# Fused attention and FFN kernel: a new order of the steady steps, with K in its own bank and variances in a score buffer

**Profile.** The page is one execution under the profiler, slowest core; times in us unless marked ns, Lnnn a source line. Parts: engine busy times, 40 slices in busy tenths (PEclk is TensorE's granted clock), DMA queues, the critical chain, the costliest instruction groups (busy, mean ns, idle before and its releaser), DMA issues.

```text
span 564.4 us, 9808 instructions; the slowest of 8 cores (560.2 to 564.4 us)
## 1 busy us (share of the span) xinstructions
PE 461.6 (82%) x2546; PEld 202.2 (36%) x2546; DVE 411.5 (73%) x661; ACT 377.4 (67%) x542; POOL 366.1 (65%) x422
## 2 busy tenths in 40 slices
PE   0668777877789899889999899989999996797573
PEld 0223333333334334344444344434444442333231
DVE  3577886574656888876777888876667988765984
ACT  1233666774758878876667888876667788573653
POOL 3253879654677788775777777786777877555331
PEclk9878999999999999999999999999999999899888
DMA  8798363995000011532220100131220011132203
GB/s 169 169 199 138 117 125 75 192 195 98 1 2 1 1 20 20 92 96 75 75 76 1 20 20 2 19 123 48 75 75 2 19 20 20 56 113 75 75 0 149
DMA packets 22291, 40.24 MB, mean 71 GB/s; under 512 B 13664, under 2 KB 15968, under 8 KB 20576
## 3 DMA queue, kind: packets, MB, share of 16 engines
q1 hardware_dynamic: 18864, 28.63, 16.0%
q0 software_dynamic: 3376, 11.01, 13.4%
HBM read 39.11 MB, written 8.39 MB: 84 GB/s over the span
## 4 chain that ended last, share of the span: by engine, by line
PE 43%; issue 15%; DVE 15%; ACT 14%; DMA 7%; POOL 5%; ACTq 0%; DVEq 0%; POOLq 0%; SPq 0%
PE d L344 13%; PE d L385 6%; PE ov L449 5%; PE d L398 4%; PE d L410 4%; DMA wv_s<-wv 4%; ACT zbq L969 3%; PE sc L427 3%; PE sc L571 2%; DVE qa L709 2%; DMA xT<-xT 2%; DVE nrm L638 2%; ACT rec L999 2%; ACT rec L997 2%; POOL pT L1184 2%
## 5 line engine op out<-in xcount | busy, mean ns | idle before, releaser
L1184 POOL TENSOR_TENSOR pT<-pT,cb_s 128x256 bf16<-128x256 bf16 x176 | 148.5, 854 | 64.5 <-ACT pT L989 64.3
L989 ACT ACTIVATE pT<-sc 128x1024 bf16<-128x1024 f32 x136 | 138.2, 1019 | 42.2 <-PE sc L427 41.4
L344 PE MATMUL d<-xT,wqk_s 128*128 128x512 bf16 x464 | 109.5, 378 | 23.3 <-ACT zbq L969 16.9
L449 PE MATMUL ov<-pT,vt 128*128 128x512 bf16 (+1 forms) x448 | 79.8, 301 | 6.2 <-POOL pT L1184 3.9
L344 PEld LDWEIGHTS d<-xT,wqk_s 128*128 128x128 bf16 x464 | 41.2, 97 | 79.7 <-issue 38.4
L1210 POOL TENSOR_SCALAR bd<-kT,hv 128x63 bf16<-128x63 bf16 (+1 forms) x128 | 60.6, 488 | 7.6 <-DVE kT L661 7.6
L700 DVE CAST vt<-d 128x512 bf16<-128x512 f32 x28 | 19.4, 691 | 57.2 <-PE d L385 57.2
L1163 POOL TENSOR_TENSOR sqq<-zbq 128x512 bf16<-128x512 bf16 x31 | 38.0, 1227 | 34.0 <-ACT zbq L969 34.0
L449 PEld LDWEIGHTS ov<-pT,vt 128*128 128x128 bf16 x448 | 41.9, 98 | 49.9 <-issue 16.0
L709 DVE TENSOR_TENSOR qa<-ov,rec 64x512 bf16<-64x512 f32 x64 | 44.0, 688 | 19.6 <-ACT rec L1002 18.5
L1217 POOL TENSOR_TENSOR xh<-xh,fb_s 128x1024 f32<-128x1024 f32 x16 | 34.0, 2126 | 36.3 <-DVE q L761 20.7
(11 more groups left out here) (109 smaller groups left out, 750.1 us busy)
## 6 DMA issues: line engine op xcount, KB each, us to landing
xh<-wqk SPq DMA_DIRECT2D x8, 1024.0 KB, 9.8
xh<-x SPq DMA_DIRECT2D x16, 512.0 KB, 3.6
out<-xh SPq DMA_DIRECT2D x16, 512.0 KB, 2.7
xT<-xT POOLq DMA_DIRECT2D x3, 1024.0 KB, 13.7
wv_s<-wv POOLq DMA_DIRECT2D x2, 1024.0 KB, 19.2
wo_s<-wo POOLq DMA_DIRECT2D x1, 2048.0 KB, 25.3
wf_s<-w POOLq DMA_DIRECT2D x1, 2048.0 KB, 19.2
xT<-xT POOLq DMA_DIRECT2D x2, 512.0 KB, 9.6
```

What stands on the lines that cost most here:

```text
L344: m = e.matmul(z_bank(n, i), wqk[:, c, k, i * 128:(i + 1) * 128], xT[g % 2][:, k, :], start=(k == 0), stop=(k == 7))
L449: m = e.matmul(ov[h][:, q0 * 128:(q0 + nq) * 128], vt[:, slot, c, 64 * h:64 * h + 128], pT[k % 4][:, h * 512 + col:h * 512 + col + nq * 12 ...
L989: e.activation(out=pT[k % 4], in_=sc[k % 2], func=AF.Exp).then_inc(s_exp, 1)
L1184: return e.tensor_mul(both(t, c0, c1), both(t, c0, c1), mb)
```

**Timings so far.**

| what | value |
|---|---|
| time, median of 3 runs | 565.87 us (565.32 to 567.61) |
| the profiled execution's own time | 566.1 us |
| its span, slowest core | 564.4 us |
| spans of the 8 cores | 560.2 to 564.4 us |
| PE, TensorE matmul, busy | 461.6 us, 82% of the span |
| DVE, VectorE, busy | 411.5 us, 73% |
| ACT, ScalarE, busy | 377.4 us, 67% |
| POOL, GpSimd, busy | 366.1 us, 65% |
| PE's share of the chain that ended last | 43%, "issue" 15%, DVE 15%, ACT 14% |

**Reference program.**

```
# per core: x is 2048 x 1024, 16 heads of 64, window 512, causal
q, k, v = split(x @ W_qkv + b_qkv)
q, k = layernorm(q), layernorm(k)            # per head, over 64
p = softmax(mask(q @ k.T / 8))               # col <= row, row - col < 512
x = layernorm(x + (p @ v) @ W_out + b_out)
n = x * rsqrt(mean(x * x) + 1e-6)
s = 127 / max(abs(n))                        # per row
y = (clip(round(n * s)) / s) @ (w_int8 * weight_scale).T + bias
out = layernorm(x + y)
```

**Modification.** It changes steps 8 to 28 (`PAIRED` to `LATE - 1`). On TensorE the list of a step becomes: scores 0 and 1, PV 3 and 4 of the step before, Q and K, scores 2 and 3, V, guard, scores 4, PV 0 and 1, the first half of the output projection or FFN tile, shift, both variances, PV 2, the second half. Before, the two halves of Q and K, of the variances and of the tile were spread one by one between the five score units, and the shift came at the end of the step. K goes to bank `d1` and not to `d0` after Q. Both variances go to the two banks of `sc1`, and one Ln of 1024 columns reads them in place of two of 512. Score unit `u` always takes buffer `u % 2`. On DVE the attention output stands ahead of the maximum and the V eviction, and the shifted queries of a chunk are made in the same step as its guard. On ACT the eviction of Q stands between the two Ln of the denominators and their Exp. On GpSimd both squares follow the guard's keys and stand ahead of masks 2 to 4.

```diff
+PAIRED = 8
+        def paired(n):
+            return PAIRED + 3 <= n < NP
+
+        def z_name(n, i):
+            return "d1" if paired(n) and i == 1 else "d0"
+
         def z_bank(n, i):
-            return half(sc[n % 2], i) if n < 3 else d0
+            if n < 3:
+                return half(sc[n % 2], i)
+            return d1 if z_name(n, i) == "d1" else d0
+
+        def sc_index(p, u):
+            if p < PAIRED:
+                return (base(p) + u) % 2
+            return u % 2 if p < LATE else (u + p - LATE) % 2
-        def var_bank(n):
+        def var_bank(n, i):
+            if paired(n):
+                return half(sc[1], i)
             return d0 if n < 3 else d1
...
             def var(n, i):
-                bank = "d0" if n < 3 else "d1"
-                take(bank)
+                bank = "sc1" if paired(n) else "d0" if n < 3 else "d1"
+                if i == 0 or not paired(n):
+                    take(bank)
...
-            for s in range(LATE):
+            for s in range(PAIRED):
...
+            for s in range(PAIRED, LATE):
+                n = chunk(s)
+                scores(s, 0)
+                scores(s, 1)
+                if s == PAIRED:
+                    e.wait_ge(s_cr, s + 2)
+                    shift(s + 1)
+                else:
+                    pv(s - 1, 3)
+                    pv(s - 1, 4)
+                z(n, 0)
+                z(n, 1)
+                scores(s, 2)
+                scores(s, 3)
+                for vu in v_units(s):
+                    v(*vu)
+                guard(n - 1)
+                scores(s, 4)
+                pv(s, 0)
+                pv(s, 1)
+                project(s, 0)
+                e.wait_ge(s_cr, n)
+                shift(n - 1)
+                var(n, 0)
+                var(n, 1)
+                pv(s, 2)
+                project(s, 1)
...
             # VectorE
+                if PAIRED <= s < LATE:
+                    scale_q(m1)
+                    if s == PAIRED:
+                        shift_queries(m2)
+                    queries(m1)
+                    keys(m1)
+                    attn_out(s - 1)
+                    if tc is not None:
+                        abs_max(tc)
+                    for vu in v_units(s):
+                        v_evict(*vu)
+                    guard_max(m1)
+                    if tc is not None:
+                        quant_scales(tc)
+                    if tb is not None:
+                        first_norm(tb)
+                    tile_evict(s, 0)
+                    shift_queries(m1)
+                    if to is not None:
+                        second_norm(to)
+                    if tc is not None:
+                        quantise(tc)
+                    tile_evict(s, 1)
+                    continue
...
             # ScalarE
+            def ln_vars(n):
+                e.wait_ge(s_var, 2 * n + 2)
+                e.activation(out=lnv, in_=sc[1], func=AF.Ln, bias=eps5).then_inc(s_lnv, 2)
...
+                if PAIRED <= s < LATE:
+                    exp_unit(s, 0)
+                    exp_unit(s, 1)
+                    denominators(s - 1, between=n)
+                    z_evict(n, 1)
+                    if tb is not None:
+                        rstd1(tb)
+                    exp_unit(s, 2)
+                    exp_unit(s, 3)
+                    exp_unit(s, 4)
+                    if to is not None:
+                        rstd2(to)
+                    if tb is not None:
+                        first_norm(tb)
+                        rms(tb)
+                    if tc is not None:
+                        quant_scale(tc, s)
+                    ln_vars(n)
+                    rstd_qk(n)
+                    continue
...
             # GpSimd
+                if PAIRED <= s < LATE:
+                    mask(s, 0)
+                    mask(s, 1)
+                    guard_keys(m1)
+                    square(n, 0)
+                    square(n, 1)
+                    mask(s, 2)
+                    mask(s, 3)
+                    mask(s, 4)
+                    biases(tx, tg)
+                    continue
```

More of the change, by code:

```diff
@@ L329, in z @@
                 if n >= 3:
-                    take("d0")
+                    take(z_name(n, i))
                 elif n == 2:
@@ L347, in z @@
                 if n >= 3:
-                    free["d0"] = (s_zb, 2 * n + i + 1)
+                    free[z_name(n, i)] = (s_zb, 2 * n + i + 1)
             def var(n, i):
-                bank = "d0" if n < 3 else "d1"
-                take(bank)
+                bank = "sc1" if paired(n) else "d0" if n < 3 else "d1"
+                if i == 0 or not paired(n):
+                    take(bank)
                 e.wait_ge(s_sq, 2 * n + i + 1)
-                e.matmul(var_bank(n), blk, sq[i], start=True, stop=True).then_inc(s_var, 1)
+                e.matmul(var_bank(n, i), blk, sq[i], start=True, stop=True).then_inc(s_var, 1)
                 free[bank] = (s_lnv, 2 * n + i + 1)
@@ L421, in scores @@
                     e.wait_ge(s_zb, 6 if u == 0 else 4)
-                if k >= 2:
-                    e.wait_ge(s_exp, k - 1)
+                b = sc_index(p, u)
+                take("sc%d" % b)
                 for r, col, q0, nq in units(g)[u][0]:
@@ L426, in scores @@
                     for h in range(2):
-                        m = e.matmul(sc[k % 2][:, h * 512 + col:h * 512 + col + nq * 128],
+                        m = e.matmul(sc[b][:, h * 512 + col:h * 512 + col + nq * 128],
                                      kT[64 * h:64 * h + 64, c, slot * 128:(slot + 1) * 128],
@@ L431, in scores @@
                 m.then_inc(s_S, 1)
+                free["sc%d" % b] = (s_exp, k + 1)
             def pv(p, u):
@@ L480, in tensor_program, with project @@
             v(*v_unit(3))
-            for s in range(LATE):
+            def project(s, hf):
+                tp, tf = proj_tile(s), ffn_tile(s)
+                if tp is not None:
+                    proj(tp, hf)
+                if tf is not None:
+                    ffn(tf, hf)
+            for s in range(PAIRED):
                 n = chunk(s)
@@ L811, in vector_program, with tile_evict @@
             centre(4)
+            def tile_evict(s, hf):
+                tp, tf = proj_tile(s), ffn_tile(s)
+                if tp is not None:
+                    h_evict(tp, hf)
+                if tf is not None:
+                    y_evict(tf, hf)
             for s in range(NP):
@@ L816, in vector_program @@
                 tb, tc, to = proj_tile(s - 1), proj_tile(s - 2), ffn_tile(s - 1)
+                if PAIRED <= s < LATE:
[22 more added lines that the diff above has]
+                    continue
                 if m1 is not None:
                     scale_q(m1)
-                if s > 8 and m2 is not None:
+                if s > LATE and m2 is not None:
                     shift_queries(m2)
@@ L840, in vector_program @@
                     v_evict(*vu)
-                if 8 < s < LATE:
-                    attn_out(s - 1)
                 if to is not None:
@@ L975, in ln_var @@
                     e.wait_ge(s_nk if i else s_nq, n)
-                e.activation(out=half(lnv, i), in_=var_bank(n), func=AF.Ln, bias=eps5).then_inc(s_lnv, 1)
+                e.activation(out=half(lnv, i), in_=var_bank(n, i), func=AF.Ln, bias=eps5).then_inc(s_lnv, 1)
+            def ln_vars(n):
+                e.wait_ge(s_var, 2 * n + 2)
+                e.activation(out=lnv, in_=sc[1], func=AF.Ln, bias=eps5).then_inc(s_lnv, 2)
             def exp_unit(p, u):
@@ L985, in exp_unit, with denominators @@
                 if units(p // 8)[u] is U_R6:
-                    e.activation(out=both(pT[k % 4], 256, 512), in_=both(sc[k % 2], 256, 512),
+                    e.activation(out=both(pT[k % 4], 256, 512), in_=both(sc[sc_index(p, u)], 256, 512),
                                  func=AF.Exp).then_inc(s_exp, 1)
                 else:
-                    e.activation(out=pT[k % 4], in_=sc[k % 2], func=AF.Exp).then_inc(s_exp, 1)
-            def denominators(p):
+                    e.activation(out=pT[k % 4], in_=sc[sc_index(p, u)], func=AF.Exp).then_inc(s_exp, 1)
+            def denominators(p, between=None):
                 e.wait_ge(s_pv, base(p + 1))
@@ L1000, in denominators @@
                                   scale=DEN))
+                if between is not None:
+                    z_evict(between, 0)
                 e.wait_ge(s_ac, step[0])
@@ L1217, in add_bias, with biases @@
                 e.tensor_add(xh[t % 4], xh[t % 4], row).then_inc(ready, 1)
+            def biases(tx, tg):
+                if tx is not None:
+                    if tx == 0:
+                        e.wait_ge(s_bo, 2)
+                    e.wait_ge(s_xh[tx % 4], 16 * (tx // 4 + 1))
+                    add_bias(tx, bo, s_xb)
+                if tg is not None:
+                    if tg == 0:
+                        e.wait_ge(s_rep, 32)
```

(4 more changed lines are left out.)

**After the run.** New time over old: 0.9675, so faster.

The changed kernel takes 548.05 us (547.13 to 548.22, 4 runs) against 566.15 us for the kernel before in the same comparison: ratio 0.9675, 95% interval 0.9657 to 0.9694. That is 18.1 us or 3.2% faster. The forecast was 555 us with 547 to 565 as its range: the result lies one microsecond inside its lower end.

What follows compares the result with a forecast made beforehand. It took TensorE as the bound in steps 8 to 28: 14.25 us of matmuls in a 15.30 us step, at most 1.05 to win. Half, 0.53, in 21 steps takes 11 us off 565.9: 555 us, range 547 to 565.

Steps and rivals of the forecast that it cites:

- TensorE bounds these steps and its waits for evictions of Q and V are what goes: Steps 8 to 28: TensorE busiest at 41.81 of 45 us; K's wait for Q's eviction and output projection's for V's removed.
- K in its own bank takes away 0.25 us and the V order 0.51 us: TensorE, each step: K's wait for Q's eviction, 0.25 us, and the output projection's for V's eviction, 0.51 us, removed.
- waits for the eviction of the tile (the residual sum) go as well, such as one of 1.08 us: TensorE: waits for the residual eviction are removed too, such as the 1.08 us at 321.57.
- a step holds 14.25 us of matmuls and so at most 1.05 us can be won: TensorE, one 15.30 us step: 14.25 us of matmul work, about 1.05 us standing still, the most a new order wins.
- Half of a bound that was too low: Steps 8 to 28: half of 1.05 us, 0.53, won in each of 21 steps, 11 us off 565.9.
- The forecast's step: The one step the prediction measured in the kernel before, from 324.46 to 339.76 us, lasting 15.30 us.
- one Ln of double width relieves ACT: ACT: one double-width Ln replaces two of 0.68 us.
- heavy steps lose some of the gain because ACT and DVE are full: Three consecutive heavy steps per group: ACT and DVE, over 80% busy, finish about when TensorE does; some gain lost there.
- the variances, now in a score buffer, could close a chain that makes each step 0.3 us longer and the kernel 572 us: Chain variance, Ln, Exp, Q and K, guard becomes the loop's length: 0.3 us more per step, 572 us; slower 0.13.

**Why the forecast was right, and where its sum was not.**

The main cause of the 18 us is that TensorE no longer waits for evictions of the one working bank twice in each light step. Light are 12 of the 21 changed steps; the 9 heavy ones hold a first norm, a maximum and a quantisation at once. Before, the chain of waits left it for Q's eviction on the way to K (0.96 us) and for V's on the way to the output or FFN tile (1.04 us), with some 1.3 us of small matmuls inside. After, that chain stays on TensorE for a whole light step of 13.66 us, 13.57 of them matmuls. The twelve light steps gave 14.6 us and the nine heavy ones 3.9.

- That TensorE bounds these steps and its waits for evictions of Q and V are what goes: right. With K alone put back behind Q in the first bank the kernel took 578.1 us, and with the tile alone put back right behind V it took 591.1, against 548.1 with the change.
- That K in its own bank takes away 0.25 us and the V order 0.51 us: the mechanism was right and the size was not. The idle figure ends at the start of the next matmul, which alone stands as 0.38 us and in a row adds 0.22; with 0.16 us for each, the two waits of a light step cost 1.06 us and not 0.76. The bare round trip (matmul end, eviction, next start) is 1.05 us in a light step where nothing stands between, and K's wait in the new order without its bank 1.26 us (1.82 in a heavy step).
- That waits for the eviction of the tile (the residual sum) go as well, such as one of 1.08 us: in part. Between 165 and 460 us Q waited for it 4.9 us in seven places before, 2.6 us in four after.
- That a step holds 14.25 us of matmuls and so at most 1.05 us can be won: this is the step of the sum that failed. The light steps won 1.22 us on average, and the shortest fell to 13.64 us; with two small instructions on DVE moved as well, steps 8 to 28 took 27.9 us less than before, where 21 times 1.05 is 22. Five groups of eight had been taken at 1.89 us, the length of a group that ends alone; run back to back, sixteen took 3.45 us, and three singles 1.73, 1.83 and 1.89, 8.90 us together and not 9.45. PV came to 2.39 us where 2.20 had been taken, scores to 1.41 where 1.60, the four small groups to 0.87 where 1.0: 13.57 us. Half of a bound that was too low gave 11 us where 18 came. Half of the right one (15.30 less 13.57 is 1.73) would have given 18.2 us, but only by luck: the gain was not 0.87 us in every step, it was 1.22 in light ones and 0.43 in heavy ones. The forecast's step was measured from K in one heavy step to K in the next, and light and heavy ones lasted much alike before (15.3 and 15.7 us).
- That one Ln of double width relieves ACT: hardly. With two Ln put back the kernel took 547.3 us, and the two took 1.25 us together against 1.09 for the one.
- That heavy steps lose some of the gain because ACT and DVE are full: the loss was right, the reason was wrong. Heavy steps lasted 15.3 us after the change, 0.43 less than before, but moving two tiny multiplies on DVE ahead of the guard's maximum, with no work taken away, brought them to 14.2 us and the kernel to 537.3. They were held by a loop through V's eviction, the maximum, those multiplies, norm, quantisation and Ln on ACT, and the score buffer that holds the variances.
- That the variances, now in a score buffer, could close a chain that makes each step 0.3 us longer and the kernel 572 us: a loop through them does bind, by way of the score unit that waits for that buffer, but in the heavy steps only, and these still got 0.43 us shorter.

The parts do not add up to the gain. The second bank alone, in the old order, made the kernel slower, 579.0 us against 566 to 567 for the kernel before, because the variances behind K then waited for K's eviction. The new order without the bank was slower too (578.1 us), and so was the whole change with the attention output left behind V's eviction (593.3 us). The bank, the attention output's place and the tile's place, each put back alone, cost 30, 45 and 43 us, more than the whole change brings; only together do they take the waits out. Taking the variances out of the working bank was not undone by itself in the new order, nor were the new places of the shift, of Q's eviction on ACT and of the squares on GpSimd, so what each of these is worth there stays open.

This is the case that the Trainium skill, page "Perfetto Trace Analysis", section "Optimizing Tensor Performance", describes when it asks that independent matmul groups rotate through different PSUM banks, so that one's evacuation overlaps the next one's matmuls. The trace agrees where the next group is in another bank: K then started with no wait behind Q. The runs add that it can merely move the wait: with K's bank changed alone, the next group in that bank, the variance, waited 0.65 us.

**What to carry to other kernels.**

When one engine is nearly always busy, do not take its bound from durations read beside gaps: find a stretch of the trace where the groups run back to back, or add up start-to-start distances. Follow each working bank through the step, and put at least one eviction round trip of other matmuls (here 1.05 us) between two groups that use it (here 1.5 us stand between V and the tile, and the tile still waited 0.2 to 0.4 us in six steps); a bank moved without the order, or the order without the bank, can be slower than neither. After such a change, look for the steps that did not get shorter: in them a small instruction far back in another engine's list may close the loop.

**What was unexpected of the hardware.**

- With the attention output late, TensorE waited 1.5 to 2.0 us in most steps before PV, and behind 12 of 14 such waits of 1.6 us or more between 165 and 450 us matmuls ran at the lower of its two clocks (1.2 in place of 2.4 GHz; groups of eight took up to 3.58 us in place of 1.89). With the tile right behind V, waits of 1.6 to 2.0 us stood elsewhere in the step, and only one of nine was followed by slow matmuls (3.27 us for eight, after 2.03 us). With K back in the first bank none was, at waits of up to 1.82 us. What tells these apart is not settled by the runs.
- Sixteen matmuls of 512 columns behind each other take 3.45 us, 216 ns each, and eight that end alone 1.89 us, 236 ns each. The Trainium skill, page "TensorE: Matmul & The Clock Gate", section "Wait — 56ns, not 53.3ns?", gives 215.7 ns from start to start at the full clock; the trace agrees with 3.45 / 16 = 215.6 ns.
- Two ScalarE instructions of 0.68 us each in a row occupy 1.25 us, so a merge of two saves less than their durations suggest: 0.16 us here.
